# Shorter loop bodies in two stages of a four-layer convolution kernel: 20 rounds to 4, and 18 supertiles to 6

### What does this kernel compute?

```python
x = x + L0(_gn(x), ...)   # 3x3 patches as 3 tokens of 48: LN, attention of 4 heads, MLP of 192, LN, sum, 1x1 conv
x = x + L1(_gn(x), ...)   # 1x1 convolutions and gates
x = x + L2(_gn(x), ...)   # below
x = x + L3(_gn(x), ...)   # B-spline convolution

def _L2_conv_ref(x, A, Bc):                       # 3x3 taps p, powers i, channels c, outputs f
    xp = jnp.pad(x, ((0, 0), (0, 0), (1, 1), (1, 1)))
    wins = jnp.stack([xp[:, :, i:i + H, j:j + W] for i in range(3) for j in range(3)])
    pw = wins[..., None] ** jnp.arange(6, dtype=x.dtype)
    P = jnp.einsum('pbchwi,fcpi->fpbchw', pw, A)
    Q = 1.0 + jnp.abs(jnp.einsum('pbchwi,fcpi->fpbchw', pw[..., 1:5], Bc))
    return jnp.transpose(jnp.sum(P / Q, axis=(1, 3)), (1, 0, 2, 3))
```

### Which lines change?

Layer 0's loop has a body of 4 rounds and runs 15 times, where it had 20 rounds and ran 3 times; rounds 0 to 2 and 63 to 66 stay written out. Layer 2's compute loops have a body of 6 supertiles and run 11 times; before, they had a body of 18, ran 3 times, and 12 supertiles were written out behind the loop. SyncE's loop in layer 2 had 6 supertiles and still has; only its constant has another name. No computing instruction, tile, wait target or DMA of any round or supertile is changed.

```diff
@@ layer 0
-ROUNDS = 20
 def steps(engine, body):
     for n in range(LEAD_IN):
         body(Plan(n, n % TURNS, n))
-    with engine.Fori(0, (LEAD_OUT - LEAD_IN) // ROUNDS) as again:
-        for i in range(ROUNDS):
-            body(Plan(again * ROUNDS + (LEAD_IN + i), (LEAD_IN + i) % TURNS, LEAD_IN))
+    with engine.Fori(0, (LEAD_OUT - LEAD_IN) // TURNS) as thrice:
+        for i in range(TURNS):
+            body(Plan(thrice * TURNS + (LEAD_IN + i), (LEAD_IN + i) % TURNS, LEAD_IN))
     for n in range(LEAD_OUT, NCHUNKS + 3):
         body(Plan(n, n % TURNS, n))
@@ layer 2
-BODY, QUEUED = 18, 6
+BODY = 6
 SUBS = BODY * NSUB
 STEPS = SUBS * NPAIR2
     with engine.Fori(0, NSUP // BODY) as it:
         for s in range(LAG_LATE, LAG_LATE + STEPS):
             step(it, s)
-    for s in range(LAG_LATE, LAG_LATE + NSUP % BODY * NSUB * NPAIR2):
-        step(NSUP // BODY, s)
```

More of the change, by code:

```diff
@@ L157 @@
 LEAD_IN, LEAD_OUT = 3, NCHUNKS - 1
-assert FS == 64 and 2 * HREST == P and SETS * FS == P and ROUNDS % TURNS == 0 and (LEAD_OUT - LEAD_IN) % ROUNDS == 0
+assert FS == 64 and 2 * HREST == P and SETS * FS == P and (LEAD_OUT - LEAD_IN) % TURNS == 0
 class Plan:
@@ L1193, in _ @@
                     sp.wait_ge(s_stored, 16 * (k + 1))
-                with sp.Fori(0, NSUP // QUEUED - 1) as it:
-                    for u in range(QUEUED):
-                        g = it * QUEUED + u
+                with sp.Fori(0, NSUP // BODY - 1) as it:
+                    for u in range(BODY):
+                        g = it * BODY + u
                         store_planes(g, u % 2)
                         load_supertile(g + SLOTS, u)
-                        load_shifted(g - 1, (u + 1) % 2, it * (QUEUED * 16) + 16 * (u + 1) + 48)
+                        load_shifted(g - 1, (u + 1) % 2, it * (BODY * 16) + 16 * (u + 1) + 48)
                         store(g - 2, u % 2)
-                for g in range(NSUP - QUEUED, NSUP):
+                for g in range(NSUP - BODY, NSUP):
                     store_planes(g, g % 2)
```

### What did one profiled run look like?

How to read it: one execution, slowest core, us unless ns; L and a number is a source line. 1 busy time by engine, 2 the same in 40 slices (tenths; PEclk the granted TensorE clock), 3 DMA queues, 4 the chain that set the end, 5 groups by cost and what they waited for, 6 DMA issues and landing times. The chain is left out here.

```text
span 9750.4 us, 137374 instructions
## 1 busy us (share of the span) xinstructions
PE 8063.8 (83%) x35042; PEld 2741.5 (28%) x35042; DVE 7793.1 (80%) x9341; ACT 7520.1 (77%) x8315; POOL 6172.1 (63%) x3354
## 2 busy tenths in 40 slices
PE   5999999999999995305888888888888888882788
PEld 2333333333333331101222222222222222220233
DVE  6777777777777776866888888888888888884887
ACT  4776667766676674556999999999999999992887
POOL 3555555555555553006998988988888999992111
PEclk9999999999999998658999999999999999996899
DMA  2000000000000001253233233233233223335554
GB/s 86 13 11 11 11 13 11 11 11 11 13 12 11 11 9 78 91 181 94 58 67 70 60 63 70 59 63 70 60 63 70 62 60 70 69 61 134 137 138 119
DMA packets 258291, 563.67 MB, mean 58 GB/s; under 512 B 71659, under 2 KB 179787, under 8 KB 244183
## 3 DMA queue, kind: packets, MB, share of 16 engines
q1 hardware_dynamic: 221746, 536.51, 22.7%
q0 software_dynamic: 35744, 17.87, 1.0%
HBM read 367.15 MB, written 186.72 MB: 57 GB/s over the span
## 5 line engine op out<-in xcount | busy, mean ns | idle before, releaser
L1229 POOL TENSOR_TENSOR l_a<-l_a 128x1018 f32<-128x1018 f32 x2117 | 3920.7, 1885 | 466.4 <-ACT l_a L1392 466.4
L1354 DVE TENSOR_TENSOR l_r<-l_pps,l_a 128x509 f32<-128x509 f32 x4234 | 2654.0, 680 | 502.1 <-PE l_pps L1242 477.4
L1392 ACT ACTIVATE l_a<-l_a 128x2036 f32<-128x2036 f32 x1194 | 2269.2, 1901 | 26.7 <-ACT l_a L1385 18.2
L1385 ACT ACTIVATE l_a<-l_qps 128x1018 f32<-128x1018 f32 x1593 | 1608.4, 1019 | 346.0 <-PE l_qps L1242 339.8
L1242 PE MATMUL l_qps<-l_mv,wst 123*128 123x509 bf16 x4248 | 1286.3, 385 | 653.1 <-DMA l_mv<-pw 408.4
L600 POOL TENSOR_TENSOR a_pr<-a_pr 128x768 f32<-128x768 f32 x384 | 896.7, 2335 | 757.3 <-DVE a_pr L538 741.4
L1242 PE MATMUL l_pps<-l_mv,wst 123*128 123x509 bf16 x4234 | 1344.2, 382 | 28.0 <-DVE l_r L1354 20.8
L1295 PE MATMUL l_aux<-l_r,l_sums 128*32 128x509 f32 x8448 | 1137.1, 610 | 189.6 <-ACT l_cs L1415 132.8
L676 ACT ACTIVATE a_g<-a_fps 128x512 f32<-128x512 f32 x1152 | 645.7, 596 | 725.8 <-PE a_fps L420 609.8
L1360 DVE TENSOR_SCALAR l_a<-l_qps 128x1018 int32<-128x1018 int32 x796 | 961.3, 1208 | 9.9 <-PE l_qps L1242 8.0
L538 DVE TENSOR_TENSOR a_pr<-a_qkv,a_at 128x768 f32<-128x768 f32 x576 | 854.8, 1536 | 2.2
(11 more groups left out here) (180 smaller groups left out, 11899.8 us busy)
## 6 DMA issues: line engine op xcount, KB each, us to landing
l_mv<-pw SPq DMA_DIRECT2D x1608, 79.5 KB
l_gx<-g SPq DMA_DIRECT2D x66, 1040.0 KB
l_sh<-planes SPq DMA_DIRECT2D x536, 127.2 KB, 6.8
planes<-l_s SPq DMA_DIRECT2D x66, 1018.0 KB, 4.6
a_xt<-g SPq DMA_DIRECT2D x192, 160.0 KB, 3.3
pw<-pw_hi SPq DMA_DIRECT2D x20, 1000.0 KB
pw<-pw_mid SPq DMA_DIRECT2D x20, 1000.0 KB
pw<-pw_lo SPq DMA_DIRECT2D x20, 1000.0 KB
```

The lines of the kernel that those rows point to most:

```text
L1229: g.tensor_tensor(a, a, a, ALU.mult).then_inc(sq_p, 1)
L1354: v.tensor_tensor(to, pps[:, (2 * m + h) % P_BANKS, 0:SUB], pair_of(A, m)[:, h, :], ALU.mult).then_inc(mul_done, 1)
L1385: s_.activation(pair_of(A, s), q, ACT.Abs).then_inc(abs_a, 1)
L1392: s_.activation(a, a, ACT.Abs_reciprocal_sqrt, bias=1.0).then_inc(root_done, GROUP)
```

### What were the times without the change?

| | |
|---|---|
| time, median of 3 runs | 9752.16 us (9741.41 to 9753.5) |
| the profiled execution's own time | 9752.16 us |
| its span | 9750.4 us, 137374 instructions |
| PE / PEld busy | 8063.8 us (83%) / 2741.5 us (28%) |
| DVE / ACT / POOL busy | 7793.1 (80%) / 7520.1 (77%) / 6172.1 us (63%) |
| instruction queues of the DMA engines | 333 packets, 5.46 MB, and 468 packets, 3.83 MB |

### Faster or slower?

Change in run time: +0.99%.

The changed kernel takes 9847.66 us, the median of 4 runs (9829.57 to 9864.85), against 9751.01 us (9741.41 to 9753.5) before: a ratio of 1.0099, 95% interval 1.0081 to 1.0118, or 97 us more. The two profiled executions span 9845.8 and 9750.4 us, 95.4 us apart.

The account below looks back on a forecast made before the run. It took four engines running in step, each close to its limit, with little slack to hide a stall. Terms of 42 + 51 + 12 = 105 us more gave 9857 us, between 9815 and 9905.

Parts of the forecast that it names:

- Layer 0: twelve jumps of 3.5 us, 42 us: Layer 0's loop goes from 2 jumps back to 14, each 3.5 us by missing matmuls in trace windows: 42 us more.
- Layer 2: eight jumps of 6.4 us, 51 us: Layer 2's loop goes from 2 jumps back to 10, each 6.4 us by missing matmuls in two windows: 51 us more.
- Twelve written-out supertiles move into the loop, 12 us: Layer 2: supertiles written out behind the loop run 1.6% faster and lose that inside it, 12 us more.
- All of it lies on the path: Both layers: no wait, load or store is taken away and engines have little slack, so all 105 us reach the end.
- The lower clock beside a jump is part of its price: At the first jump of layer 2: the lower clock beside it is already inside the matmul counts behind 6.4 us.
- The other side: jumps free and an even pace at 9695 us: Layer 2's looped supertiles reach the written-out pace, 57 us in all, and jumps cost nothing: about 9695 us; chance of faster 0.03.
- the even pace that spoke against it: In the body of 18 supertiles, pace is even between jumps, so no sign that a short body speeds it up.

Follow-up runs that it names:

- run 9: Kernel before with layer 2's compute loops at a body of 6 supertiles passed 9 times, 12 supertiles still written out behind: 9779.57 us, ratio 1.0025.

### Why was the prediction right, with one term too large?

**What made the kernel slower.** The main cause is 20 more taken jumps on each compute engine, 12 in layer 0 and 8 in layer 2: branches from the end of a loop's body back to its start. After a taken jump an engine stands until instructions have been fetched anew. TensorE's branch lasts 3.3 to 3.9 us in layer 0 and 4.2 to 5.6 in layer 2 where one that falls through lasts 0.08 us. Each taken one, and none that falls through, has the start of a 16 KB instruction packet in it, and the instruction queues bring some 18 KB more for each added jump of an engine. At the end of the time that is 3.5 us a jump in layer 0 and 4.9 us in layer 2, 42 + 39 = 81 of the 95 us between the two profiles; 12 more are the slower pace of the twelve supertiles that went into the loop. The Trainium skill, "Runtime: NRT & Kernel Launch", section "Instruction fetch mechanics", says that a taken branch whose target isn't in the current window of two pages forces a DMA fetch before execution goes on; the trace agrees: TensorE's instruction queue has a packet in every taken branch and rises by 0.90 MB, some 0.1 MB of it for the 1552 more instructions that TensorE ran.

**Layer 0: twelve jumps of 3.5 us, 42 us.** Right. The stage grew by 41.5 us, and the price is the same with a body of 4 rounds as with one of 20: pass lengths of 1154.3 and 233.6 us give one round of 57.5 and one jump of 3.5 us for both. With layer 0's loops alone short the stage grew by 39.6 us. That the price came out right to a tenth is partly luck, since the forecast counted missing matmuls in two windows: in the changed kernel a window with one jump lacks 5 to 19 of 164, which would be 1.7 to 6.6 us, while the passes themselves differ by 5 us at most (232.1 to 237.2).

**Layer 2: eight jumps of 6.4 us, 51 us.** The step that was mis-sized. A jump costs 4.9 us there by the pass lengths (1193.1 us for 18 supertiles, 401.0 for 6), 4.5 us by a run with six more jumps and nothing else (27.0 us), and 5.1 by the growth of the stage (53.1 us less the 12 of the next term, over eight jumps). The 6.4 us came from the matmul counts of two windows of 197.9 us, 907 and 906 for 937, and such counts are coarse. The branch's own rows in the trace of before would have come nearer but not all the way: its two passes took 1192.1 and 1194.1 us, and less 18 supertiles at 197.9/3 us that is 5.7 us a jump. The difference of 6.4 and 4.9 over eight jumps is 12 us of the forecast's 105.

**Twelve written-out supertiles move into the loop, 12 us.** Right, and the reason is now shown. They ran 1.6% faster, and it was forecast that they lose it. At the counts 952 and 937 a window a written-out one takes 66.0 x 937/952 = 65.0 us, so twelve lose 12 us. The pace comes from the constant targets: with the whole of layer 2 in one pass, where every target is a constant, the fast pace held in the middle of the stage too, and 109622 instructions did what 137374 had done. 39 + 12 = 51 us stand against a stage that grew by 53.1; unchanged code of that stage differs by up to 10 us between kernels, so the split is no finer than that. Three terms of 42, 39 and 12 us make 93 of the 95 us, and the change measured 97.

**All of it lies on the path.** Right, but for more reasons than a full TensorE. With TensorE's loops alone short the kernel took 105 us more, the two stages 85.9 (with all short 97 and 94.6); with the other three alone short it still took 66.5 us more. At the jump of those three that was looked at, ScalarE stands 2.0 us behind its own branch and TensorE waits for it. The costs of the two halves don't add up (171 us apart, 97 together) because the engines jump at the same step and their stalls lie over each other. With TensorE's jumps moved two rounds away from the others' in layer 0, a pass lost 8.8 us instead of 3.5; four of five runs of that kernel took 116 to 138 us more than the kernel before, and one, not explained, 50.

**The lower clock beside a jump is part of its price.** Right. In the kernel after, the windows at a jump of layer 2 read:

```profile
5320.00:5323.50 3.50, 0.00 (x0) 0.00 (x0) 0.15 (x1) 2.03 (x2) 3.50 (x2) 0.71 0.65 151
5323.50:5327.00 3.50, 3.37 (x11) 0.76 (x12) 1.88 (x3) 0.00 (x0) 1.90 (x2) 0.50 0.67 136
```

TensorE does nothing in the first, and the granted clock then falls to 0.50, the lower of its two levels, 1.2 GHz. Over the whole kernel TensorE's busy time rose from 8063.8 to 8108.7 us for the same 35042 matmuls: part of a jump's price is paid as slower matmuls behind the stall.

**The other side: jumps free and an even pace at 9695 us.** Didn't happen. No body tried made the jump free. Its sum was also off: with jumps that cost nothing the four that the kernel before takes go too, 20 us at the forecast's prices, so it should have read 9675. And the even pace that spoke against it was even only over three supertiles: in the loop one takes 65.4 or 67.0 us (18 of the 51 without a jump are the longer sort), written out 64.9 to 65.2. A kernel with no jumps and constant targets does take 9660 us (one run), but that needs the opposite change, the loops written out.

### What carries over to other kernels?

A hardware loop around a software pipeline isn't free: count taken jumps on each engine, and read their price from the length of a pass at the branch's own rows, rather than from a dent in a window. Engines that meet at every step pay the longest stall once when they jump at the same step, and pay each stall when they jump apart, so keep their loop ends together and make bodies as long as the program size allows. Targets worked out from a loop's register cost instructions at every wait; where a stage is bound by all its engines at once, writing it out gains that as well as the jumps.

### What was not expected of the hardware?

- ScalarE's taken branch is recorded with 45 ns, and the stall of 2.0 us stands behind it as idle time for issue; TensorE's is inside the branch's own record, 3.3 to 6.7 us over all runs (the longest with layer 2's loop of 6 run 9 times). The Trainium skill, "Advanced Engine Details and Errata", section "Control Flow Timing", has a compare-and-branch at about 108 ns; the branches that fall through agree in order, at 83 ns on TensorE, and the taken ones there don't.
- TensorE's instructions came in packets of 16.4 KB (5.46 MB in 333), and the other engines' in packets of 8.2 KB (3.83 MB in 468); 20 jumps of TensorE added 55 of its packets. Its longest branches have two packets started in them instead of one: 4.7 to 5.2 us in layer 0 where one packet goes with 3.3 to 3.9, and 6.0 to 6.7 us in layer 2 where one goes with 4.2 to 5.8.
- With constant targets and no jumps the kernel took 9659.5 us in one run, 89 us less than the kernel before beside it: layer 0 was 35.3 us shorter, of which two jumps explain 7, and layer 2 58.9 us, of which two jumps explain 10.
